# Resampler attention: key projection from rounded and rest parts in five one-pass fp32r matmuls instead of plain fp32

**Profiler page.** One profiled execution on the slowest core, in us unless ns is written; L12 is line 12 of the kernel. 1 busy time (PEld: TensorE's weight loads), 2 busy tenths in 40 slices (PEclk: granted clock), 3 DMA queues, 4 the chain that ended last, 5 costly groups with the idle time before them and its releaser, 6 DMA issues. The chain is left out here.

```text
span 5268.5 us, 105210 instructions
## 1 busy us (share of the span) xinstructions
PE 4349.4 (83%) x41600; PEld 3395.0 (64%) x41676; DVE 3168.1 (60%) x5359; ACT 2318.5 (44%) x4075; POOL 1096.3 (21%) x813
## 2 busy tenths in 40 slices
PE   6999999999976347999877999997697999992266
PEld 4676767676754225888745888885586888871155
DVE  4777777777744664444334676664565676667712
ACT  2454545454523212444332666663334666651033
POOL 1334343434313420000030111010320111000012
PEclk9999999999988767999988999998798999996598
DMA  2111111111100003343101111110011111112264
GB/s 65 39 45 39 43 40 44 40 44 40 47 16 16 4 12 110 111 113 104 38 21 37 38 37 39 37 40 13 16 36 50 38 39 38 38 28 97 101 219 133
DMA packets 223149, 276.87 MB, mean 53 GB/s; under 512 B 34148, under 2 KB 192620, under 8 KB 221805
## 3 DMA queue, kind: packets, MB, share of 16 engines
q1 hardware_dynamic: 215820, 251.65, 16.4%
q0 software_dynamic: 6880, 18.85, 1.7%
HBM read 250.86 MB, written 29.88 MB: 53 GB/s over the span
## 5 line engine op out<-in xcount | busy, mean ns | idle before, releaser
L534 POOL TENSOR_TENSOR b_e_sum<-b_e_sum,b_e 128x1024 f32<-128x1024 f32 (+1 forms) x176 | 422.6, 2401 | 739.1 <-ACT b_e L740 739.1
L1247 DVE TENSOR_REDUCE b_max_parts<-b_maxima 128x4 f32<-128x1024 f32 (+1 forms) x448 | 497.7, 1111 | 112.3 <-PE b_maxima L1089 102.0
L839 DVE TENSOR_TENSOR b_eL<-b_e,b_eH 128x1024 fp32r<-128x1024 f32 (+1 forms) x208 | 445.8, 2143 | 121.2 <-ACT b_eH L743 119.7
L1216 ACT ACTIVATE b_e<-b_scores 128x1024 f32<-128x1024 f32 (+1 forms) x416 | 405.1, 1022 | 149.1 <-PE b_scores L1110 149.1
L740 ACT ACTIVATE b_e<-b_pair 128x1024 f32<-128x1024 f32 (+1 forms) x208 | 213.1, 1025 | 434.0 <-PE b_pair L603 434.0
L1259 DVE TENSOR_TENSOR b_e_of_both<-b_e 128x1024 f32<-128x1024 f32 x192 | 235.2, 1225 | 277.4 <-ACT b_e L1216 277.4
L792 DVE TENSOR_REDUCE b_max_parts<-b_pair 128x1 f32<-128x1024 f32 (+1 forms) x256 | 252.2, 988 | 210.8 <-PE b_pair L577 210.7
L603 PE MATMUL b_pair<-b_qH,b_kHX 128*128 128x512 f32 (+1 forms) x832 | 346.2, 416 | 5.0 <-DVE b_qS L807 2.6
L1062 PE MATMUL b_kv<-b_cX,b_w_hi 128*128 128x256 f32 (+1 forms) x896 | 260.1, 302 | 94.7 <-ACT b_values L1202 72.4
L1106 PE MATMUL b_scores<-b_q_of_pair,b_keys 32*128 32x128 f32 x6656 | 313.4, 300 | 8.8 <-ACT b_e L1216 7.5
L1192 ACT ACTIVATE b_keys<-b_kv,b_bk_bv 128x256 f32<-128x256 f32 (+1 forms) x448 | 181.3, 455 | 263.1 <-PE b_kv L1062 263.1
(11 more groups left out here) (540 smaller groups left out, 11745.5 us busy)
## 6 DMA issues: line engine op xcount, KB each, us to landing
b_raw<-in_ctx_tiles_dram SPq DMA_DIRECT2D x192, 256.0 KB, 2.8
b_raw<-in_ctx_tiles_dram SPq DMA_DIRECT2D x208, 224.0 KB, 2.5
b_w<-in_l_experts_dram SPq DMA_DIRECT2D x64, 384.0 KB, 10.8
b_ctx_for_stats<-in_ctok_dram SPq DMA_DIRECT2D x96, 193.0 KB, 2.5
b_ctx_tok<-in_ctok_dram SPq DMA_DIRECT2D x96, 192.0 KB, 2.7
b_xT<-in_ctxT_dram SPq DMA_DIRECT2D x48, 256.0 KB
slots_x<-zero_rows SPq DMA_DIRECT2D x94, 128.0 KB, 1.8
b_x_in<-slots_x SPq DMA_DIRECT2D x94, 128.0 KB, 2.5
```

What stands on the lines that cost most here:

```text
L534: nc.gpsimd.tensor_tensor(es[0:KT[n], u, :], es[0:KT[n], u, :], e[0:KT[n], s, :], ALU.add).then_inc(es_added, 1)
L839: nc.vector.tensor_tensor(eL[r, s, :], e[r, s, :], eH[r, s, :].bitcast(F32), ALU.subtract).then_inc(eL_ready, 1)
L1216: nc.scalar.activation(e[0:n, s, o, :].rearrange("p (c r n) -> p r c n", c=KD, r=PAIRS), Q[0:n, :, o, :, :], ACT.Exp).then_inc(exp_done, 1)
L1247: nc.vector.tensor_reduce(mx[:, half * 4:half * 4 + 4, (v + ahead) % VISITS], M[:, :, :].rearrange("p x (y n) -> p (x y) n", y=2)[:, :, 0: ...
```

**Timings so far.**

| what | value |
| --- | --- |
| median of 3 runs | 5270.84 us (5267.04 to 5286.33) |
| profiled execution | 5270.31 us, span 5268.5 us |
| mean granted TensorE clock | 0.917 |
| the whole span: PE, DVE, ACT, POOL busy | 83%, 60%, 44%, 21% |
| 2200 to 2300 us (inside the changed loop): PE, DVE, ACT, POOL busy | 100.00, 43.02, 45.72, 7.28 us; clock 1.00; DMA share 0.41 |
| SyncE's queue, 26 issue entries from 2268.05 to 2301.61 us, about one context | 18.95 us in issues |

**Task.**

```python
def _L1_xattn_ref(x, latents, mask, ...):
    DIM_IN, DIM_LAT, DIM_HEAD = (192, 256, 64)
    INNER = 256; HEADS = 4; SCALE = DIM_HEAD ** (-0.5)
    xn = layernorm(x, ln_x_g, ln_x_b)            # x: the context, 16 x 1601 x 192
    ln = layernorm(latents, ln_l_g, ln_l_b)      # 16 x 64 x 256
    q = ln @ Wq.T
    kv = jnp.concatenate([xn @ Wkv.T, ln @ Wlkv.T], axis=1)
    k, v = (kv[..., :INNER], kv[..., INNER:])
    q, k, v = (split_heads(q), split_heads(k), split_heads(v))
    qn = rmsnorm(q, qn_g) * SCALE
    kn = rmsnorm(k, kn_g)
    attn = jnp.einsum('bhid,bhjd->bhij', qn, kn)
    attn = jnp.where(full_mask[:, None, None, :], attn, -jnp.finfo(attn.dtype).max)
    attn = jax.nn.softmax(attn, axis=-1)
    out = jnp.einsum('bhij,bhjd->bhid', attn, v)
    return out.transpose(0, 2, 1, 3).reshape(b, m, INNER) @ Wo.T + bo
```

**Modification.** Weights, bias and context are each split into a part rounded to fp32r (H) and the rest (L), as fp32r tiles. The product is made of H x H, L x H, H x L over the 128 features, then a matmul over 128 rows which hold the last 64 features twice (rounded weight by rounded context and by rest context), and one over 67 rows (rest weight by rounded context, and three rows of bias parts by deviation parts). That makes five one-pass matmuls per 512 keys and half of the dimensions in place of two fp32 ones. ScalarE makes the rounded copies, VectorE the rests, once per group and once for the weights. SyncE loads the last 64 features twice and copies three rows of deviations per 128 keys instead of one, in a step of its own (send_rows). The tiles sc and e move into memory of another tile.

```diff
-    LOAD_GROUP = {14: 0, 12: 1, 11: 2, 9: 3}
+    LOAD_GROUP = {17: 0, 15: 1, 13: 2, 11: 3}
+    SPLIT_GROUP = {12: 0, 10: 1, 8: 2, 6: 3}
+    SEND_ROWS = {14: 0, 12: 1, 11: 2, 9: 3}
+    ROWS = DHEAD + 3
...
                 def load_group(c, g):
                     w, n = c * 4 + g, size(g)
+                    if w >= 2:
+                        sp.wait_ge(x_hi, w - 1)
+                        sp.wait_ge(x_lo, w - 1)
+                    cols = slice(g * GROUP, g * GROUP + n)
+                    sp.dma_start(raw1[:, w % 2, 0:n], t["ctxT1"][c, :, cols]).then_inc(group_in[w % 2], 16)
+                    for i in range(2):
+                        sp.dma_start(raw2[i * DHEAD:(i + 1) * DHEAD, w % 2, 0:n],
+                                     t["ctxT2"][c, :, cols]).then_inc(group_in[w % 2], 16)
+
+                def send_rows(c, g):
+                    w, n = c * 4 + g, size(g)
                     done = w - 3
                     if done >= 0:
                         sp.wait_ge(projected, done // 4 * VISITS + min(done % 4 * 2 + 2, VISITS))
-                    cols = slice(g * GROUP, g * GROUP + n)
-                    sp.dma_start(xT1[:, w % 3, 0:n], t["ctxT1"][c, :, cols]).then_inc(group_in[w % 3], 16)
-                    sp.dma_start(xT2[0:CL - 1, w % 3, 0:n], t["ctxT2"][c, :, cols]).then_inc(group_in[w % 3], 16)
                     sp.wait_ge(rows_out, c + 1)
                     for i in range(-(-n // P)):
                         r = min(P, n - i * P)
-                        sp.dma_start(xT2[CL - 1:CL, w % 3, i * P:i * P + r],
-                                     std_rows[g * 4 + i:g * 4 + i + 1, c % 2, 0:r]).then_inc(group_in[w % 3], 16)
-
+                        for row, x in enumerate((0, 0, 1)):
+                            sp.dma_start(xS[DHEAD + row:DHEAD + row + 1, w % 3, i * P:i * P + r].bitcast(F32),
+                                         std_rows[g * 4 + i:g * 4 + i + 1, c % 2, x, 0:r].bitcast(F32)).then_inc(rows_in[w % 3], 16)
...
                 def project(c, p):
                     w, (g, js) = c * VISITS + p, GROUPS_OF_SLOT[p]
-                    n, x = size(g), (c * 4 + g) % 3
-                    pe.wait_ge(group_in[x], group_count(c, g))
+                    n, x = size(g) + size(g) % 2, c * 4 + g
+                    pe.wait_ge(x_hi, x + 1)
+                    pe.wait_ge(x_lo, x + 1)
+                    pe.wait_ge(rows_in[x % 3], rows_count(c, g))
...
-                        nc.tensor.matmul(out, w1[:, dims], xT1[:, x, 0:n], start=True, stop=False)
-                        last = nc.tensor.matmul(out, w2[:, dims], xT2[:, x, 0:n], start=False, stop=True)
+                        hi, lo, low = xH[:, x % 2, 0:n], xL[:, x % 2, 0:n], xHL[:, x % 2, 0:n]
+                        nc.tensor.matmul(out, wH[:, dims], hi, start=True, stop=False)
+                        nc.tensor.matmul(out, wL[:, dims], hi, start=False, stop=False)
+                        nc.tensor.matmul(out, wH[:, dims], lo, start=False, stop=False)
+                        nc.tensor.matmul(out, wHH[:, dims], low, start=False, stop=False)
+                        last = nc.tensor.matmul(out, wS[:, dims], xS[:, x % 3, 0:n], start=False, stop=True)
                     last.then_inc(projected, 1)
...
+                def round_context(c, g):
+                    w, n = c * 4 + g, size(g)
+                    act.wait_ge(group_in[w % 2], (w // 2 + 1) * 48)
...
+                    nc.scalar.copy(xH[:, w % 2, 0:n], raw1[:, w % 2, 0:n])
+                    nc.scalar.copy(xS[0:DHEAD, w % 3, 0:n], raw2[0:DHEAD, w % 2, 0:n])
+                    nc.scalar.copy(xHL[:, w % 2, 0:n], raw2[:, w % 2, 0:n]).then_inc(x_hi, 1)
...
+                def split_context(c, g):
+                    w, n = c * 4 + g, size(g)
+                    dve.wait_ge(x_hi, w + 1)
+                    nc.vector.tensor_tensor(xL[:, w % 2, 0:n], raw1[:, w % 2, 0:n], xH[:, w % 2, 0:n].bitcast(F32), ALU.subtract)
+                    low = xHL[DHEAD:P, w % 2, 0:n]
+                    nc.vector.tensor_tensor(low, raw2[DHEAD:P, w % 2, 0:n], low.bitcast(F32), ALU.subtract).then_inc(x_lo, 1)
+
+                def split_rows(c):
+                    dve.wait_ge(rows_hi, c + 1)
+                    nc.vector.tensor_tensor(std_rows[:, c % 2, 1, :], std_all[:, :], std_rows[:, c % 2, 0, :].bitcast(F32),
+                                            ALU.subtract).then_inc(rows_out, 1)
```

More of the change, by code:

```diff
@@ L2493, in _ @@
                     last.then_inc(transposed, 1)
-DHEAD_SCALE = 64 ** -0.5
+DHEAD = 64
+DHEAD_SCALE = DHEAD ** -0.5
 def unit_rms_block(nc, m, q_tok, kv_tok, qT, klT, gk, H):
@@ L2563, in resampler_attention_block @@
     GROUPS_OF_SLOT = ((0, (0,)), (0, (1,)), (1, (0,)), (1, (1,)), (2, (0,)), (2, (1,)), (3, (0, 1)))
-    LOAD_GROUP = {14: 0, 12: 1, 11: 2, 9: 3}
+    LOAD_GROUP = {17: 0, 15: 1, 13: 2, 11: 3}
+    SPLIT_GROUP = {12: 0, 10: 1, 8: 2, 6: 3}
+    SEND_ROWS = {14: 0, 12: 1, 11: 2, 9: 3}
+    ROWS = DHEAD + 3
+    F32R = mybir.dt.float32r
     with ctx:
@@ L2567, in resampler_attention_block @@
         ctok = sb("ctx_tok", [P, 8, 2, CT])
-        xT1, xT2 = sb("xT1", [P, 3, GROUP]), sb("xT2", [CL, 3, GROUP])
+        raw1, raw2 = sb("raw1", [P, 2, GROUP]), sb("raw2", [P, 2, GROUP])
+        xH, xL = sb("xH", [P, 2, GROUP], F32R), sb("xL", [P, 2, GROUP], F32R)
+        xHL = sb("xHL", [P, 2, GROUP], F32R)
+        xS = sb("xS", [ROWS, 3, GROUP], F32R)
+        wH, wL = sb("wH", [P, HD], F32R), sb("wL", [P, HD], F32R)
+        wHH, wS = sb("wHH", [P, HD], F32R), sb("wS", [ROWS, HD], F32R)
+        bias_parts = sb("bias_parts", [CL, 2, HD], F32R)
         stats, mv = sb("stats", [P, MT, 6]), sb("mv", [P, 4, MT, 2])
@@ L2571, in resampler_attention_block @@
         root = sb("std_and_rms", [P, 3, MT + MT * H])
-        std_rows = sb("std_rows", [MT, 2, P])
+        std_all = sb("std_all", [MT, P])
+        std_rows = sb("std_rows", [MT, 2, 2, P], F32R)
         rstd = sb("rstd", [P, 3, MT])
@@ L2580, in resampler_attention_block @@
         vl = sb("vl", [P, HD])
-        sc, e = sb("scaled", [P, 2, 2 * W]), sb("e", [P, 2, 2 * W])
+        sc, e = (m.xnT[:, n, :].rearrange("p (x n) -> p x n", x=2) for n in range(2))
         el = sb("e_latents", [P, W])
@@ L2597, in resampler_attention_block @@
         tok_in = [sem(f"tok_in{k}") for k in range(8)]
-        group_in = [sem(f"group_in{k}") for k in range(3)]
+        group_in = [sem(f"group_in{k}") for k in range(2)]
+        rows_in = [sem(f"rows_in{k}") for k in range(3)]
+        w_hi, w_lo, bias_hi, bias_lo, bias_in = (sem(x) for x in ("w_hi", "w_lo", "bias_hi", "bias_lo", "bias_in"))
+        x_hi, x_lo = sem("x_hi"), sem("x_lo")
+        rows_copied, rows_hi = sem("rows_copied"), sem("rows_hi")
         stats_done, var_parts, var_done = sem("stats_done"), sem("var_parts"), sem("var_done")
@@ L2663, in load_group @@
                         r = min(P, n - i * P)
-                        sp.dma_start(xT2[CL - 1:CL, w % 3, i * P:i * P + r],
-                                     std_rows[g * 4 + i:g * 4 + i + 1, c % 2, 0:r]).then_inc(group_in[w % 3], 16)
+                        for row, x in enumerate((0, 0, 1)):
+                            sp.dma_start(xS[DHEAD + row:DHEAD + row + 1, w % 3, i * P:i * P + r].bitcast(F32),
+                                         std_rows[g * 4 + i:g * 4 + i + 1, c % 2, x, 0:r].bitcast(F32)).then_inc(rows_in[w % 3], 16)
+                sp.wait_ge(bias_lo, 1)
+                for row, x in enumerate((0, 1, 0)):
+                    sp.dma_start(wS[DHEAD + row:DHEAD + row + 1, :].bitcast(F32), bias_parts[CL - 1:CL, x, :].bitcast(F32)).then_inc(bias_in, 16)
                 for v in range(3):
@@ L2676, in _ @@
                             load_group(c, g)
+                    for ahead, g in SEND_ROWS.items():
+                        c, v = at(k, ahead)
+                        if v == 0 and real(c):
+                            send_rows(c, g)
                     c, v = at(k, 6)
@@ L2715, in _ @@
                 pe.wait_ge(loaded, 16)
+                pe.wait_ge(w_lo, 1)
+                pe.wait_ge(bias_in, 48)
+                hold_waits(pe, m)
                 def scores(c, v):
@@ L2746, in project, with rows_count @@
                         dims = slice(j * P, (j + 1) * P)
-                        nc.tensor.matmul(out, w1[:, dims], xT1[:, x, 0:n], start=True, stop=False)
-                        last = nc.tensor.matmul(out, w2[:, dims], xT2[:, x, 0:n], start=False, stop=True)
+                        hi, lo, low = xH[:, x % 2, 0:n], xL[:, x % 2, 0:n], xHL[:, x % 2, 0:n]
[4 more added lines that the diff above has]
+                        last = nc.tensor.matmul(out, wS[:, dims], xS[:, x % 3, 0:n], start=False, stop=True)
                     last.then_inc(projected, 1)
-                def group_count(c, g):
+                def rows_count(c, g):
                     w = c * 4 + g
```

(52 more changed lines are left out.)

**Outcome.** Run time went up by 4.1%.

The changed kernel takes 5491.36 us (median, 5487.48 to 5496.88) against 5278.06 us before on the same chips: a ratio of 1.041, 95% interval 1.0391 to 1.043. It is slower by 213 us. The forecast was 5340 us in a range up to 5390.

What follows compares the result with a forecast made beforehand. The prediction took TensorE to bound the loop before and SyncE's queue after the change: 72 us more in the loop, about 5 at the start, some 8 back at the end, so 5271 + 69 = 5340 us, range 5295 to 5390.

Steps and rivals of the forecast that it cites:

- That SyncE would end last: Resampler's main loop: SyncE's issues, about 38 us per context, exceed TensorE's 30.2, so TensorE and VectorE wait for rows and tokens.
- That the queue would need 38 us per context: SyncE's queue in the loop: 20 us now, plus 26 x 0.62 = 16.2 for rows and 4 x 0.53 = 2.1 for loads.
- That the loop would take what the queue issues: Main loop: 16 contexts each grow by 4.5 us, from 33.5 to SyncE's 38 us, 72 us more.
- The start and the end: Outside the loop: more rows and split weights ahead of the first projection add about 5 us; the end gives back some 8.
- The size of TensorE's gain: Projections of 512 keys: about 1.2 us instead of 1.72, six per context, some 3.3 us less, leaving TensorE 30.2 us per context.
- The way to the other side: Main loop: burst row DMAs issue faster, SyncE stays under 30 us, TensorE's 53 us come through: 5218 us; faster given 0.09.
- the casts and subtractions fit by their sums: Main loop: ScalarE's copies add about 5.5 us per context, VectorE's subtractions 4 to 8; both stay under 25 us.

**Why the prediction had the direction and missed the size.**

The main cause of the measured 213 us is SyncE's queue. It issues every DMA of the loop one after the other, and the change gives it 26 more per context, of 512 bytes each, at 0.62 us apiece. The loop went from 33.5 us per context, at which TensorE set the pace, to 46.0 us, and in the changed kernel TensorE stands for 6.4 us per context until the rows of deviations have come.

| kernel | time, us | us per context |
| --- | --- | --- |
| before | 5270.84 to 5279.8 | 33.5 |
| before, with 39 row DMAs per context instead of 13 | 5342.98 | 37.2 |
| changed | 5491.36 | 46.0 |
| changed, norms read ahead of the split | 5466.66 | 44.8 |
| changed, four raw buffers | 5403.02 | 40.6 |
| changed, 12 row DMAs per context | 5362.58 | 38.5 |
| changed, 12 row DMAs and four raw buffers | 5332.37 | 36.6 |
| the same, norms read ahead of the split | 5293.41 | 34.4 |

**That SyncE would end last: right.** The forecast had SyncE's issues above TensorE's work, and TensorE and VectorE waiting for rows and tokens. With 12 row DMAs in place of 39 and the same bytes, 129 of the 213 us came back, and the kernel before, given the 39 row DMAs and nothing else of the change, lost 67 us. The price of 0.62 us apiece held: twelve took 7.5 us in the changed kernel. Both waits are in its trace, 6.4 us per context of TensorE and 8.4 us of VectorE. The Trainium skill, DMA: Bandwidth & Descriptors, section "Issuing engines are not separate DMA queues", calls the time that an issuing sequencer spends on a DMA "usually small relative to the DMA itself". Here it was not small: a row took 0.62 us to issue, and TensorE went on 1.4 us behind the last issue of a burst. SyncE's queue was in issues for 39.5 us of a context of 47.7 us, while the 16 DMA engines were busy for 31% to 35% of the time.

**That the queue would need 38 us per context: a little low.** With the wait taken away by four buffers it needed 40.6 us, with hardly a gap between entries. 38 came from entries of one context of the kernel before. In the full queue a burst of twelve rows took 7.5 to 8.3 us in the context looked at, a load for the statistics mostly 0.47 us instead of 0.33, and the three rows of the group of 65 keys 2.46 us, where 0.62 us apiece gives 1.9. The missing 2.6 us make 2.6 x 16 = 42 us.

**That the loop would take what the queue issues: wrong, and this is the step that failed.** The forecast was 16 x (38 - 33.5) = 72 us: it summed the issues and took the waits of SyncE for none. But a queue that is full can still have to wait. The load of a group's raw context waits until VectorE has split the group two back, as there are two buffers, and that split is placed one or two visits later in VectorE's list than the load in SyncE's. So SyncE had to let VectorE get ahead of it by up to two visits, while VectorE needs tokens that SyncE issues three visits ahead. Each waited for the other in turn: SyncE 6.2 us per context for the split, VectorE 8.4 us for tokens. With four buffers in place of two, and all 39 row DMAs, the loop fell from 46.0 to 40.6 us: 5.4 x 16 = 86 us, and 88 in the whole time. The two terms, 42 and 86, with the 72 that were forecast make the loop's 200 us. The wait can be seen in the diff by setting the place of each load beside the place of the split that frees its buffer.

**The start and the end: too low.** The forecast added 5 us ahead of the first projection and took off 8 behind the last. Counted from the first load of the weights of this part, the first projection starts after 86.9 us before and after 97.8 us in the changed kernel. It starts after 92 us in the changed kernel with 12 row DMAs and in the kernel before with 39, so the row DMAs make about 5 of the 11 us; what the splitting of the weights costs was not measured alone. The 8 us at the end did not come back. From the start of the last projection to the end it is 2718.3 us before and 2730.4 us in the changed kernel, and between 2718.1 and 2729.3 us in the other runs; why is open.

**The size of TensorE's gain: nearly right, but not what it is worth.** The forecast had 1.2 us for a projection instead of 1.72, and 3.3 us less per context. Six times 0.52 is 3.1, and with the 1.25 us measured it is 2.8. TensorE's work at full clock comes to about 30 us per context, an estimate from the last kernel of the table (34.4 us, 95% busy, mean clock 0.92). The way to the other side, 5218 us with SyncE out of the way, was nevertheless too good. With 12 row DMAs and four buffers SyncE had room, and the kernel took 5332.37 us. TensorE stopped 3.80 us per context before it could write the norms, because VectorE's read of the last ones stood behind a split that waits for three casts of ScalarE. It then ran 4.4 us at a granted clock of 0.61, between the two levels of 1.2 and 2.4 GHz, so that a pooling visit took 2.93 us instead of 1.56. That the casts and subtractions fit by their sums (both engines busy about 54%) was true, but what counted was where they stand in the lists. The read moved ahead of the split gave 39 us back. 34.4 us per context remained, with 5% of TensorE's time idle and a mean clock of 0.92; its remaining wait is for the split, 1.5 us once per context. So with all three obstacles out the change is worth nothing here: 5293.41 us, 0.27% above the kernel before (interval 0.16% to 0.38%). Splits placed earlier, and rows issued from another engine's queue, weren't tried.

The Trainium skill, TensorE: Matmul & The Clock Gate, section "HAM oscillation — how this bites in real kernels", describes a loop in which a wait in every turn throws the clock back each time, so that the next turn starts slow. The traces agree in part. In the kernel with 12 row DMAs and four raw buffers the granted clock fell from 1.00 to 0.50 in each of the thirteen stops of 3.8 us from 2060 to 2560 us, or within two microseconds behind it. With the norms read ahead of the split the stops were 1.5 us; it fell so in nine of twelve, and three were followed by no fall (behind 2210.84, 2354.19 and 2497.54 us).

**What to carry to other kernels.**

Count the issues of a DMA queue as work of an engine: entries times their length in the timeline, per turn of the loop, beside the same sum for TensorE; one DMA that reads four partitions into one row costs about the same issue as one that reads a single partition, so rows are gathered in few DMAs. Then go through the queue's waits: for each load, the place of what frees its buffer must be earlier in that engine's list than the load's own, or a queue without spare time waits as well. And where a faster engine needs prepared operands, look at what stands behind the preparation in each in-order list, a small read that frees a PSUM bank above all: here a stop of 3.8 us cost twice each time, once itself and once in the clock behind it.

**What the runs showed of the hardware.**

A DMA of one row of 512 bytes takes at least as long to issue on SyncE's queue (0.62 us) as most loads of 128 to 256 KB (0.33 to 0.59 us). The merged DMA of four partitions into one row of 2 KB takes about as long: three in 1.94 us in most groups, 0.65 us apiece, against twelve in 7.5 us. Its timeline, in the kernel with 12 row DMAs and four raw buffers:

```profile
2301.99 1.94 SPq L2688 DMA_DIRECT2D b_xS<-b_std_rows  x3
```

The rows of the group of 65 keys cost more, three in 2.45 us, 0.82 apiece, though each carries about half as much as a row of 512 bytes. No run tells why.
